# Adjacency attention on one core: the row projection begun one block ahead, the prelude reordered, each product with V between the score products of its step

### Which function is being tuned?

```python
def _L0_gnn_ref(query, key, value, adj_matrix, Wq, bq, Wk, bk, Wv, bv, Wm, bm):
    q = query @ Wq.T + bq
    k = key @ Wk.T + bk
    v = value @ Wv.T + bv
    scores = jnp.einsum('nd,md->nm', q, k) / q.shape[0] ** 0.5
    adj_scores = scores * adj_matrix
    adj_scores = jnp.where(jnp.abs(adj_scores) < 1e-05, -1000000000.0, adj_scores)
    prob = jax.nn.softmax(adj_scores, axis=-1)
    x = jnp.einsum('nm,md->nd', prob, v)
    return x @ Wm.T + bm
h = jnp.maximum(_layernorm(x, axis=-1), 0.0)
out = x + _L0_gnn_ref(h, key, value, adj, Wq, bq, Wk, bk, Wv, bv, Wm, bm)
```

### What was edited?

- The projection of block B+1 runs after steps 1 and 2 of block B (before: steps 4 and 5), its split at steps 3 and 4 of VectorE and ScalarE (before: 6 and 7). The normalised rows are prepared one block earlier still (steps 5 and 7, for block B+2), and their DMA transpose is issued at the end of a block.
- Within a step the product with V (and in block 0 a value tile) stands between the two score products instead of behind both.
- In the prelude the matrix A is made before the bias rows; value tiles are transposed two ahead instead of one; key jobs have three buffers instead of two, are spread over two iterations each from iteration 6 on, and take a scale from the first half of the keys alone (each half of the keys has its own); the second half's squares, adjacency loads and value stores move later.

```diff
-        KJ = (190, 159)
+        KJ = (190, 159, 45)
...
+        KEY_TOP = (3, 16)
...
         def kjob_at(i):
-            return [j for j in range(8) if 9 + (3 * j) // 2 == i]
+            return [((i - 6) // 2, (i - 6) % 2)] if 6 <= i < 22 else []
...
# sync
+            def next_kjob(j):
+                sp.wait_ge(s_kT[j % 3], 16 * (j // 3))
+                load_kjob(kjob_tile(j), j % 3)
...
             load_kjob(kjob_tile(1), 1)
             load_key(2)
+            transpose_h(0)
             load_key(3)
-            transpose_h(0)
-            for s in range(4, 8):
-                load_key(s)
+            sp.wait_ge(s_rows_ps, 3)
+            sp.wait_ge(s_asq, DT)
+            load_kjob(kjob_tile(2), 2)
+            load_key(4)
+            load_key(5)
+            load_x(1)
             store_v(0)
...
-                if B < NR - 1:
-                    transpose_h(B + 1)
...
+                if B < NR - 1:
+                    store_q(B + 1)
                 transpose_p(B - 1, 3)
...
-                if B < NR - 1:
-                    store_q(B + 1)
                 if B < NR - 2:
-                    load_x(B + 2)
+                    transpose_h(B + 2)
+                if B < NR - 3:
+                    load_x(B + 3)
# tensor
             v_transpose(0)
+            v_transpose(1)
             for i in range(V_EARLY):
-                v_transpose(i + 1)
+                v_transpose(i + 2)
                 v_product(i)
...
                     product(b, u, 1, 0, True)
+                    between()
                     if U:
                         pe.wait_ge(s_c12, U)
                     product(b, u, 6, 1, True)
...
                     product(b, u, 7, 2, True)
+                    between()
                     pe.wait_ge(s_X, U + 1)
                     product(b, u, 2, 0, False)
...
                     product(b, u, 5, 1, False)
+                    between()
                     pe.wait_ge(s_Z, U + 1)
                     product(b, u, 4, 2, False)
...
                     product(b, u, 3, 1, False)
+                    between()
...
+                    def between():
+                        if B == 0:
+                            i = V_EARLY + step
+                            if i + 2 < NT:
+                                v_transpose(i + 2)
+                            v_product(i)
+                        b, q = divmod(8 * B + step - LAG, 8)
+                        if 0 <= b < NB:
+                            weigh(b, q)
+
                     if B < NB:
-                        scores(B, step)
-                    if B < NR - 1 and step == 5:
-                        for f in range(2, DT):
-                            project(B + 1, f)
...
-                    if B < NR - 1 and step == 4:
-                        pe.wait_ge(s_hT, 16 * (B + 2))
...
+                        scores(B, step, between)
+                    else:
+                        between()
+                    if B < NR - 1 and step in (1, 2):
+                        if step == 1:
+                            pe.wait_ge(s_hT, 16 * (B + 2))
...
+                        for f in (2 * step - 2, 2 * step - 1):
                             project(B + 1, f)
# vector, steps of a block
-                        if job:
-                            row_scales(B + 1)
...
-                        if job:
-                            h_lo(B + 1)
...
                         if job:
-                            h_dots(B + 1)
+                            q_sums(B + 1)
+                            q_lo(B + 1, 0)
                     if step == 4:
...
+                        if job:
+                            q_lo(B + 1, 1)
...
                         weights(B - 1)
+                        if B < NR - 2:
+                            row_scales(B + 2)
                     if step == 6:
...
-                        if job:
-                            q_sums(B + 1)
-                            q_lo(B + 1, 0)
...
-                        if job:
-                            q_lo(B + 1, 1)
...
+                        if B < NR - 2:
+                            h_lo(B + 2)
+                            h_dots(B + 2)
```

More of the change, by code:

```diff
@@ L140, in adjacency_attention @@
         sc_q = sb("sc_q", [P, 5])
-        sc_k = sb("sc_k", [P, 5])
-        bound_sq = sb("bound_sq", [P, 2])
+        sc_k = [sb(f"sc_k{i}", [P, 5]) for i in range(2)]
+        bound_sq = sb("bound_sq", [P, 3])
         v_alpha = sb("v_alpha", [P, 1])
         inv_pv = sb("inv_pv", [P, 1])
-        inv_qk = sb("inv_qk", [P, 1])
+        inv_qk = sb("inv_qk", [P, 2])
         q_alpha = sb("q_alpha", [P, 1])
@@ L216, in adjacency_attention @@
         s_vld = [sem(f"s_vld{i}") for i in range(2)]
[L218 to L223, removed]
+        s_kin = [sem(f"s_kin{i}") for i in range(3)]
+        s_kt = [sem(f"s_kt{i}") for i in range(3)]
+        s_ktj = [sem(f"s_ktj{i}") for i in range(3)]
+        s_khi = [sem(f"s_khi{i}") for i in range(3)]
+        s_klo = [sem(f"s_klo{i}") for i in range(3)]
+        s_kT = [sem(f"s_kT{i}") for i in range(3)]
         s_kTa = sem("s_kTa")
@@ L380, in _ @@
             load_key(2)
+            transpose_h(0)
             load_key(3)
-            transpose_h(0)
-            for s in range(4, 8):
-                load_key(s)
+            sp.wait_ge(s_rows_ps, 3)
+            sp.wait_ge(s_asq, DT)
[3 more added lines that the diff above has]
+            load_x(1)
             store_v(0)
[L386 to L389, removed]
             store_q(0)
-            load_x(1)
-            store_v(1)
             for j in range(8):
+                if j == 1:
+                    load_key(6)
                 transpose_kjob(j)
+                if j and j + 2 < 8:
+                    next_kjob(j + 2)
+                if j == 0:
+                    store_v(1)
                 if j == 2:
+                    load_key(7)
                     store_v(2)
@@ L398, in _ @@
                     store_v(3)
+                    for u in range(2):
+                        sp.wait_ge(s_ksq_a, 14 + 2 * u)
+                        sp.wait_ge(s_ksq_d, 14 + 2 * u)
+                        load_adj(0, u)
+                if j == 6:
+                    transpose_h(1)
+                    load_x(2)
             def transpose_p(b, j):
@@ L563, in _ @@
             pe.wait_ge(s_wq, 16)
[L564 to L567, removed]
             pe.wait_ge(s_wk, 16)
[L569 to L576, removed]
             for e in range(DT):
-                if e < 3:
-                    pe.wait_ge(s_rows, (1, 2, 4)[e])
-                else:
+                if e == 3:
                     pe.wait_ge(s_fro, 1)
@@ L586, in _ @@
                 last.then_inc(s_a_ps, 1)
+            pe.wait_ge(s_rep, 3)
             pe.wait_ge(s_clo, DT)
-            pe.wait_ge(s_rows, 5)
+            for f in range(DT):
+                for j in range(DT):
+                    nc.tensor.matmul(bank[6][:, f:f + 1], wk_sb[:, j, f * P:(f + 1) * P], b_cols[:, 0, j:j + 1],
+                                     start=(j == 0), stop=(j == DT - 1))
+            for j in range(DT):
+                last = nc.tensor.matmul(bank[6][:, DT:DT + 1], b_rep[:, 0, j, :], b_cols[:, 1, j:j + 1],
+                                        start=(j == 0), stop=(j == DT - 1))
+            last.then_inc(s_rows_ps, 1)
+            for j in range(DT):
+                last = nc.tensor.matmul(bank[4][:, :], b_rep[:, 1, j, :], wq_sb[:, j, :],
+                                        start=(j == 0), stop=(j == DT - 1))
+            last.then_inc(s_rows_ps, 1)
             pe.wait_ge(s_asq, DT)
+            pe.wait_ge(s_rows, 3)
             nc.tensor.matmul(bank[7][:, 0:2 * DT], ones, sq_sums[:, 1:3, :].rearrange("p i f -> p (i f)"),
@@ L593, in _ @@
             pe.wait_ge(s_vcol, 1)
-            nc.tensor.matmul(bank[4][0:1, 0:P], top_col[:, 0:1], ident, start=True, stop=True).then_inc(s_vcolT, 1)
+            nc.tensor.matmul(bank[6][0:1, 0:P], top_col[:, 0:1], ident, start=True, stop=True).then_inc(s_vcolT, 1)
+            pe.wait_ge(s_bm, 16)
+            for i in range(DT):
+                nc.tensor.matmul(bank[5][:, :], b_rep[:, 2, i, :], wmT[:, i, :], start=(i == 0), stop=False)
+            nc.tensor.matmul(bank[5][:, :], ones[0:1, :], bm_row, start=False, stop=True).then_inc(s_rows_ps, 1)
             def v_transpose(i):
                 half, t = place(i)
-                if i == 0:
+                if i < 2:
                     pe.wait_ge(s_val[4], 16)
-                    pe.wait_ge(s_vscale, 1)
-                if i >= 2:
+                    pe.wait_ge(s_rows, 4 + i)
+                else:
                     pe.wait_ge(s_vTlo, i - 1)
@@ L641, in _ @@
                         project(0, f)
[L642 to L648, removed]
+                for g in range(2):
+                    if i == KEY_TOP[g]:
+                        pe.wait_ge(s_kcol, g + 1)
```

(176 more changed lines are left out.)

182 lines of the change are left out of this document (66 added, 116 removed).

### Where does the old version spend its time?

How to read it: one execution, slowest core, us unless ns; L and a number is a source line. 1 busy time by engine, 2 the same in 40 slices (tenths; PEclk the granted TensorE clock), 3 DMA queues, 4 the chain that set the end, 5 groups by cost and what they waited for, 6 DMA issues and landing times.

```text
span 1664.2 us, 19239 instructions
## 1 busy us (share of the span) xinstructions
PE 1524.6 (92%) x7190; PEld 723.4 (43%) x7190; DVE 1147.1 (69%) x1939; ACT 687.4 (41%) x868; POOL 122.0 (7%) x103
## 2 busy tenths in 40 slices
PE   8676797899998998999899999999999999999998
PEld 4342353344444444444444444344444444444443
DVE  2854477766768767768666765677777777777775
ACT  2453344444444445444444433333443433334332
POOL 0102200100101001010100100000100001011000
PEclk9888899999999999999999999999999999999999
DMA  9378617656575665767647589856666666676655
GB/s 357 88 247 178 138 38 181 149 132 154 138 190 147 162 163 133 171 160 190 157 126 163 139 252 275 244 161 174 168 162 170 178 183 180 172 179 173 167 135 114
DMA packets 425392, 282.31 MB, mean 170 GB/s; under 512 B 363601, under 2 KB 363601, under 8 KB 425042
## 3 DMA queue, kind: packets, MB, share of 16 engines
q1 hardware_dynamic: 425298, 281.07, 64.5%
HBM read 147.86 MB, written 42.99 MB: 115 GB/s over the span
## 4 chain that ended last, share of the span: by engine, by line
PE 54%; DVE 20%; issue 4%; DMA 3%; ACT 2%; SPq 1%; DVEq 0%; ACTq 0%
PE bank L653 26%; PE bank L711 24%; PE bank L626 4%; DVE arena L1243 3%; DVE arena L1216 2%; DVE arena L1228 2%; DMA arena<-arena 2%; DVE arena L1225 2%; DVE arena L1130 2%; DVE arena L1201 1%; ACT arena L800 1%; DVE bn L1084 1%; DVE arena L1193 1%; ACT arena L896 1%; DMA arena<-k_scr 1%
## 5 line engine op out<-in xcount | busy, mean ns | idle before, releaser
L711 PE MATMUL bank<-arena 128*128 128x512 f16 x3072 | 707.5, 380 | 8.5 <-DMA arena<-arena 8.4
L653 PE MATMUL bank<-arena 128*128 128x512 f16 x2688 | 647.1, 389 | 67.5 <-DVE arena L1130 53.6
L711 PEld LDWEIGHTS bank<-arena 128*128 128x128 f16 x3072 | 302.0, 98 | 375.0 <-DMA arena<-arena 10.9
L653 PEld LDWEIGHTS bank<-arena 128*128 128x128 f16 x2688 | 265.0, 100 | 403.7 <-DVE arena L1130 61.0
L874 ACT ACTIVATE arena<-arena 128x1024 f32<-128x1024 f32 x128 | 134.8, 1053 | 403.9 <-DVE arena L1216 403.9
L882 ACT ACTIVATE arena<-arena,neg_max 128x2048 f32<-128x2048 f32 x64 | 128.2, 2002 | 164.6 <-DVE neg_max L1235 164.6
L1216 DVE SCALAR_TENSOR_TENSOR arena<-arena,c_all 128x1024 f32<-128x1024 f32 x128 | 167.6, 1310 | 19.9 <-DVE arena L1201 3.7
L1228 DVE CUSTOM_DVE_ANT_0 arena<-arena 128x1024 f32<-128x1024 f32 x128 | 158.9, 1242 | 19.2 <-DVE arena L1225 1.0
L1189 DVE SCALAR_TENSOR_TENSOR arena<-bank,inv_qk,arena 128x512 f32<-128x512 f32 x64 | 48.0, 751 | 173.6 <-PE bank L653 173.6
L1243 DVE SCALAR_TENSOR_TENSOR arena<-arena 128x1024 f16<-128x1024 f32 x128 | 156.6, 1223 | 6.0 <-ACT arena L896 4.2
L619 PE MATMUL bank<-arena 128*128 128x512 f16 x384 | 104.6, 430 | 44.6 <-DVE arena L1054 40.2
(11 more groups left out here) (163 smaller groups left out, 890.4 us busy)
## 6 DMA issues: line engine op xcount, KB each, us to landing
arena<-in_adj_dram SPq DMA_DIRECT2D x64, 1024.0 KB, 6.0
q_scr<-arena SPq DMA_DIRECT2D x16, 896.0 KB, 4.5
arena<-q_scr SPq DMA_DIRECT2D x16, 896.0 KB, 5.5
arena<-in_L_gnn_value_dram SPq DMA_DIRECT2D x8, 1024.0 KB, 14.3
arena<-in_x_dram SPq DMA_DIRECT2D x16, 512.0 KB, 5.5
arena<-in_L_gnn_key_dram SPq DMA_DIRECT2D x8, 1024.0 KB, 6.8
arena<-in_L_gnn_key_dram SPq DMA_DIRECT2D x32, 256.0 KB, 3.0
o_scr<-arena SPq DMA_DIRECT2D x32, 256.0 KB, 2.8
```

What stands on the lines that cost most here:

```text
L653: ins = nc.tensor.matmul(bank[target][:, :], q7[b % 2][:, hq, qo, f * P:(f + 1) * P], k7[u][:, :, ko, hk, f, :], start=(first and i == 0), ...
L711: last = nc.tensor.matmul(bank[O_BANK + r][:, :], pT[j % 2][:, hp, q % 2 * 4 + k, :], v16[:, t, hv, :], start=(t == 0 and i == 0), stop=(t ...
```

### How long did it take before?

| what | value |
|---|---|
| three runs | 1658.52, 1667.38, 1667.54 us; median 1667.38 |
| profiled execution: time, span | 1665.99 us, 1664.2 us |
| busy share: TensorE, its weight loads, VectorE, ScalarE, GpSimd | 92%, 43%, 69%, 41%, 7% |
| mean granted TensorE clock | 0.966 |
| TensorE busy, clock in 40 to 200 us | 111.4 of 160 us, 0.79 to 0.87 |
| TensorE busy, VectorE busy, clock in 300 to 600 us (first sixteen blocks) | 275.1, 212.6 of 300 us, 0.95 |
| TensorE busy, VectorE busy, clock in 1300 to 1600 us (last sixteen blocks) | 299.9, 223.7 of 300 us, 1.00 |

### What happened to the run time?

The edit saved 3.6% of the run time.

The changed kernel takes 1605.55 us (median of four runs, 1598.18 to 1609.9) against 1666.68 before: a ratio of 0.9635, 95% interval 0.9593 to 0.9676. It is 61 us faster; 93 had been forecast, and the time lies less than 1 us inside the upper end of the range (1606). The profiled execution has a span of 1596.4 us, 67.8 less than before.

A forecast was written before the change was run, and what follows sets the result against it. The prediction took TensorE to set the end where the change acts, its waits being the time to be had. Summed: 1667 - 66 (first sixteen blocks) - 35 (prelude) + 8 (second half) = 1574 us, range 1545 to 1606.

The forecast's parts named there:

- The waits for the projected rows: First sixteen blocks: TensorE's 53.6 us of waits for the last split go, as projection comes half a block early.
- The waits for the right half of row 1: First sixteen blocks: TensorE's 8.5 us of waits go, as the product with V ahead of product 6 gives 2.6 us.
- The clock: First sixteen blocks: fewer TensorE pauses give back some granted clock, 0.95 to 0.97 there; 4 us put on it.
- The prelude: Ahead of the blocks: most of the 40.2 us value-row waits go and clock is regained; -35 us, DMA queues the limit.
- The price of the placement: Second half: first transpose follows a later product 6, 6.8 us needed against 6.5; some 0.5 us in 16 blocks, +8.
- The rival in which the change is slower: All 32 blocks: late transposes meet lost slack, waits of 3.5 us or more lower the clock; 1700 us, slower 0.03.

### Why the prediction came out right, and which terms were wrong

**The main cause is the early projection.** With the reordered prelude alone the kernel took 1649.6 us; with the early projection added, and the products with V left where they had been, 1555.6: 94 us from that one part. (The projection, its split and the earlier preparation of the rows were moved together, not one by one.) The reordered prelude is worth 15 us of the kernel before's 1664.9 (ratio 0.9892, 0.9854 to 0.9929). The placement of the products with V between the score products costs 50 us of the sum (ratio 0.9337 without it, 0.9635 with it). That adds up to 59 of the 61 measured. The forecast of "faster" rested on the right part; of its five terms, one was right, one was right for the wrong reason, and three were mis-sized. That the time still lies in the range of 1545 to 1606 is partly luck: 66 us had been put on the early projection together with its clock and the waits for row 1, which gave 94, and this made up for part of what the prelude and the placement fell short by.

**The waits for the projected rows: right.** The prediction removed 53.6 us of them because the rows are ready half a block early. They are gone. Put back into the changed kernel, the old pipeline brings 87.7 us of them and 1737.3 us.

**The waits for the right half of row 1: wrong reason.** The prediction gave their 8.5 us to the new placement, because the product with V ahead of product 6 leaves 2.6 us more. With the placement undone in all blocks there were none at all, while the prelude alone kept 9.4 us. So the early pipeline removed them. That it did so because it took the row normalisation out of steps 1 to 3 of VectorE's queue is argued from that queue's order; it was not tried by itself. In the kernel before, the placement alone did bring them from 8.5 to 3.4 us, and lost more than that in a new wait of 6.1 us for row 2.

**The clock: mis-sized, 4 us for some 28.** Most waits of 3.65 us were followed by matmuls at half speed. Timeline of the kernel before, at the start of a block, one step on, and at the start of the next block:

```profile
609.80 4.24 PE L653 MATMUL bank<-arena 128*128 128x512 f16 x12 [3.65 <-DVE arena L1130]
...
616.68 2.75 PE L653 MATMUL bank<-arena 128*128 128x512 f16 x12
...
660.43 2.76 PE L653 MATMUL bank<-arena 128*128 128x512 f16 x12 [3.65 <-DVE arena L1130]
```

The same twelve matmuls took 4.24 us behind the first wait and 2.75 later. Behind the next wait, just as long, they took 2.76: of the fourteen waits of 3.65 us in this trace ten were followed by slow matmuls and four were not. With the prelude alone thirteen of fourteen waits of 3.65 to 4.0 us were. The prediction's condition for its slowest case, that each wait of 3.5 us or more lowers the clock, therefore did not hold for each of them, and the 28 us are a sum over waits that cost something and waits that did not. Over the blocks: with the prelude alone, 3199 matmuls took 710 us, of which TensorE stood 60.8; with the early projection 3191 took 620 and it stood 0.1. Of the 90 us, then, 61 are waits and some 28 are matmuls at the lower clock (mean granted clock 0.96 there, 1.00 here). A mean clock of 0.96 looks like little, but 4% of 710 us is the 28. The Trainium skill ("TensorE: Matmul & The Clock Gate", section "Wait — 56ns, not 53.3ns?") gives 426.7 ns from start to start of 512 columns at 1.2 GHz and 215.7 at 2.4. The traces agree: with the old row pipeline put back, six took 2.54 us to the next start behind a wait of 6.24 (423 ns each); at full clock twelve took 2.59 (216 each).

**The prelude: mis-sized, 23 us for 35, of which 15 were left at the end.** The first score product began 22.8 us earlier. With the prelude alone it was 21 us, and 5 of them were lost again in blocks 1 to 15 (749.2 us against 744.0); why was not followed. The prediction held that key jobs spread out and with a third buffer remove most of the waits for value rows. Those did fall, from 40.2 to 12.6, though the maximum of the keys' squares, now taken in two halves, waits 15.2 us where it had waited 2.1. Nor did the key jobs get faster: the eight key transposes took no less time than before: 74 us from the first issue to the end of the last one's (108.8 to 182.7), before 70 (125.4 to 195.0). They only began 17 us earlier. What sets their pace is not shown. The prediction named the DMA queues as the limit and still counted on 35; the DMA share is now 1.00 from 110 to 190 us, but it was 0.81 in the kernel before, at about the same pace. In the chain that ended last, key jobs go round through the sync engine's issue of a transpose (8.54, 7.67 and 8.21 us), the load behind it, GpSimd, ScalarE and VectorE. Issuing the key loads ahead of the transposes moved the waits and not the time (1604.9 us). The Trainium skill ("Trainium Kernel Development and Optimization", section "Key Constraints") says that DMAs issued from different engines' queues run on the same 16 DMA engines, and that issuing from several engines saves only the issue time. No run here tried another queue.

**The price of the placement: 50 us where 8 had been forecast, and partly by another mechanism.** In the second half the prediction saw 0.5 us a block lost at the first transpose of the probabilities, because its split follows product 6 (its own terms, 6.8 us needed and 6.5 there, give 0.3). The loss is there, at 0.9 us a block (477.3 us against 466.7 for twelve). But the chain starts at product 4 and goes through the row maximum, the exponent, a split and the first sum on ScalarE, and from there to VectorE's split and the transpose; product 6 is not on it. This chain takes 16.0 us. TensorE had 19.4 us of other work to cover it before, and has 15.5 now, because product 4 stands behind one more product with V (2.6 us) and the product with V that needs the transpose comes 1.3 us earlier in its step: the slack was used up, and the block became a loop of 39.5 us or more. Undone in the second half alone, the kernel took 1580.7 us, 25 less, and blocks 38.85. The prediction took the first half to be covered by the projection; the other 25 us were lost there, as 1580.7 went to 1555.6 when the placement was undone in all blocks: by the marks of the traces some 11 in block 0 and 17 in blocks 1 to 15, which took 673.5 us with the placement and 656.6 without. The trace of the changed kernel shows much of it as waits of the score products for row 2 (7.0 us, none without the placement), for value tiles in block 0 (12.7 against 3.4), and for transposes (4.0 up to block 16, against 0.4). Which link of each of these chains the placement stretches was not followed further.

**The rival in which the change is slower** forecast 1700 us from late transposes in all blocks. Its mechanism is real, and in the kernel before the placement alone did bring 1760.5; there the largest wait was that for the projected rows, 87.4 us, because the projection's second part fell behind a product with V. With the rows projected early, the transposes' waits came to 26.0 us in all, and the whole price of the placement to 50.

### What carries over to other kernels?

When an engine is to be kept busy by filling work, look up what the filler itself waits for: moved half a step forward, a product whose input came some 3 us ahead of its use became the new wait. Work that feeds the next iteration is best begun where a whole stretch of other work still lies ahead of its use; here that was worth more than the waits alone, since the clock came back too. Price a wait on TensorE with the slow matmuls behind it, and try parts of a combined change alone: one of three took back half of what another gave.

### What did the runs show of the hardware?

A mean granted clock of 0.96 hid some 28 us: behind pauses of 3.65 us, recurring once a block, the next twelve matmuls took 4.2 to 5.3 instead of 2.75 us. The same pause did not always cost this: in the kernel before, ten of fourteen were followed by slow matmuls. With no pauses the clock stayed at 1.00 for 620 us.

Issuing a DMA transpose of a key job held the sync engine's queue for 4.2 to 8.5 us in the changed kernel's prelude (probability transposes in the second half of the kernel before: 2.0 us, median), and transfers that stood behind it waited for that: one issue ran from 114.67 to 123.21 us, and the key load behind it was issued at 123.26.

The same placement edit cost 94 us in the kernel before and 50 on top of the early projection: the price of an order depends on which loop is the longest.
